# Orders, bank homes and the last stores of a deformable convolution with a mixture of experts, laid anew

## The chip, the cores and the metric

One core of a Trainium2 chip runs the kernel alone. The metric is the device time of one execution in microseconds, the median of several runs. All arithmetic is float32 (some matmul operands are float32r).

## The reference

The input x is (4, 64, 16, 16): four images of 64 channels and 256 pixels. What is computed:

```
n   = (x - mean_c(x)) / sqrt(var_c(x) + 1e-6)              # over the channels of a pixel
om  = conv3x3(n, w_off) + b_off                             # 27 channels: 9 taps x (dy, dx, mask)
s_k = bilinear(n, pixel + tap k + (dy_k, dx_k)) * sigmoid(mask_k)
x   = x + sum_k w_dcn[:, :, k] @ s_k                        # deformable convolution
t   = tokens of x (4 x 256 tokens of 64)
u   = (t - mean(t)) / sqrt(var(t) + 1e-5)
top2 of (u @ Wg + bg), softmax over the two -> weight of each of 8 experts
out = t + sum_e weight_e * (gelu(u @ W1[e] + b1[e]) @ W2[e] + b2[e])   # hidden width 256
```

## The kernel before, in words

The program has no loops over data in the usual sense. Each engine works through a hand-laid list of steps, PE_ORDER (TensorE), ACT_ORDER (ScalarE), DVE_ORDER (VectorE) and POOL_ORDER (GpSimd), lines 45 to 68. A step's name is a kind and numbers: `M2.3` is kind M, image 2, chunk 3. Every engine runs its list strictly in order; a step first waits on the semaphores of what it reads. How many increments it waits for is counted from the list of the producer: upto(step) (line 129) is the number of steps of that kind in the producer's list up to and including that step. So the order of a list also decides what a wait means.

PSUM is eight banks. HOMES gives each TensorE step that needs one bank its bank (home 0 to 7), PAIR_HOMES gives steps that need two a pair (pair n is banks 2n and 2n+1). take_bank and take_two (lines 860, 863) make a TensorE step wait until the step that had that bank before it has been read out.

The stages, in the order of the work:

- Head. VectorE computes the channel statistics and the normalised tokens (stats, xn); TensorE transposes them (xnT). Three copies leave each transposed image: xpl and xpu into the two halves of the padded image (lines 477 and 481 on ScalarE, 756 on VectorE), xq into a plain copy (485, 760). For images 2 and 3 the plain copy is turned: token_columns (line 449) writes it with x and y exchanged. conv (line 901) reads the padded image, twelve matmuls.
- Images 0 and 1 (DIRECT): omT transposes the offsets, VectorE makes positions, distances and hats (pos, dist, relu, haty), then products pr (line 634), which are the sampling matrices; T (line 947) transposes them, E copies them out of PSUM (line 526 on ScalarE, 811 on VectorE).
- Images 2 and 3 (SPREAD): R picks the offset rows, ScalarE and VectorE make hat rows (ay, tm, al, tl; hr), these are written to DRAM in three parts (write_rows, line 306; for image 2 from SyncE, for image 3 by GpSimd's step dw3) and come back spread over all partitions in five chunks of three DMAs per image (lines 355 and 358, all issued by SyncE). pd (line 645) multiplies a chunk in place.
- PA and PB (line 937) project an image with the convolution weights; ea and eb copy that out. M (line 963) multiplies projection and sampling matrix, chunk by chunk, and accumulates all nine taps in one bank. xr (line 672) adds the bank to x in the tile xc.
- Second norm: oT transposes x, st and lna normalise on VectorE, with the power -0.5 taken on GpSimd (rstdt), xT transposes back, xs copies. gate, top, idx and wd find the two experts of each token and their weights; wdT, wts, sp and ss spread the weights over partitions. sel0 on GpSimd (line 397, four selects) and selr0 on ScalarE make the constant that sp multiplies with. fold0 (line 593) makes the constant that sums two halves.
- Experts: half h is images 2h and 2h+1. Step H{h}.{j}.{c} is the first layer (line 1014), g the GELU on ScalarE (line 554), O{h}.{j} the second layer (line 1025), tmp{h}.{j} bias and weight on VectorE (line 839: one operand in PSUM, one in SBUF). j runs over four pairs of experts.
- The end: GpSimd sums tmp's over j into ya (steps ya, line 440, both operands and the result in SBUF). For half 0 the fold F0 (line 1033) sums the two partition halves of ya and waits for ya0.3. For half 1 the last pair is done in two token halves z: O1.3.z and tmp1.3.z; Fa1.z (line 1041) folds ya, which has j up to 2 (step ya1.2), F1.z (line 1047) adds the fold of tmp1.3.z. fin (line 846) adds a fold to xc, and SyncE stores xc:

```
359  sp.wait_ge(fin_ready, upto("fin0"))
360  sp.dma_start(out[0:2]..., xc[:, 0, :])
361  for z in range(NT):
363      sp.wait_ge(fin_ready, upto(f"fin1.{z}"))
364      sp.dma_start(out[2:4]...[:, part], xc[:, 1, part])
```

VectorE's last steps are fin0, fin1.0, fin1.1, in this order; TensorE's are F0, Fa1.0, Fa1.1, F1.0, F1.1.

Of the kernel before, what the change touches and what calls it, by code (L numbers as in the profile page):

```python
# [1088 lines left out]
```

## Time and profile before

| | us |
|---|---|
| median of 3 runs | 87.37 (87.21 to 88.03) |
| the profiled execution, its own time | 87.34 |
| its span, first to last instruction | 85.5 |
| TensorE matmuls busy | 79.6 (556 instructions) |
| VectorE busy | 64.3 |
| ScalarE busy | 47.6 |
| GpSimd busy | 21.7 |

The span is what the trace covers; the profiled execution's own time is 1.8 us more. The granted TensorE clock is 1.00 of full speed in the whole span (2.4 GHz). Matmuls are pipelined and their ends are modelled, so TensorE's busy time has its gaps partly covered. In the rows, PE is TensorE's matmuls, DVE VectorE, ACT ScalarE, POOL GpSimd, SPq the issues of SyncE; L12 is a line of the kernel.

### The profile page before, as it was taken

The numbers are of one execution on the slowest core, as the hardware profiler recorded it, in microseconds if no ns is written. First come the engines' busy times: TensorE is split into PE (matmuls) and PEld (weight loads), VectorE is DVE, ScalarE is ACT, GpSimd is POOL, SyncE is SP. The second block draws the span as 40 slices with busy tenths as digits, with TensorE's granted clock in tenths as the row PEclk, the third lists the DMA queues.
The fourth block names the chain that finished last, engine by engine and source line by source line (L and its number), as shares of the span: only waits on it lengthen the run. The fifth ranks groups of instructions, "written<-read, shape, count | busy, mean of one in ns | idle before, by whom it ended". The sixth has DMA issues, their size and how long they took to land.

```text
span 85.5 us, 1756 instructions
## 1 busy us (share of the span) xinstructions
PE 79.6 (93%) x556; PEld 46.8 (55%) x556; DVE 64.3 (75%) x196; ACT 47.6 (56%) x93; POOL 21.7 (25%) x39
## 2 busy tenths in 40 slices
PE   3997998999999999999999999999999999999940
PEld 3994653985776976665656363423454334234430
DVE  5995969999899999999999987897366355034730
ACT  4203798995987547502014793941399998364000
POOL 7964000002138853000300000601720014004700
PEclk9999999999999999999999999999999999999999
DMA  0540019803399999999997000000000000000022
GB/s 22 152 141 2 2 8 274 351 17 121 101 261 296 343 316 317 331 323 326 322 315 213 6 0 4 0 0 0 0 8 0 0 0 0 0 0 0 0 74 56
DMA packets 7192, 10.05 MB, mean 117 GB/s; under 512 B 1690, under 2 KB 3520, under 8 KB 7184
## 3 DMA queue, kind: packets, MB, share of 16 engines
q1 hardware_dynamic: 6848, 9.55, 37.3%
q0 software_dynamic: 192, 0.30, 1.1%
q8 instruction: 5, 0.08, 0.4%
q10 hardware_dynamic: 144, 0.10, 0.4%
q14 instruction: 3, 0.02, 0.1%
HBM read 9.08 MB, written 0.85 MB: 116 GB/s over the span
## 4 chain that ended last, share of the span: by engine, by line
PE 73%; DVE 15%; POOL 3%; issue 3%; POOLq 2%
PE banks L1014 17%; PE banks L1025 13%; PE banks L963 10%; PE banks L947 7%; DVE spread_hats L645 7%; PE banks L871 6%; PE banks L901 4%; PE banks L937 4%; DVE front L634 2%; PE banks L1005 2%; POOLq L151 2%; PE banks L887 1%; POOL ya L440 1%; PE banks L996 1%; PE banks L909 1%
## 5 line engine op out<-in xcount | busy, mean ns | idle before, releaser
L554 ACT ACTIVATE front<-banks,b_col 128x512 f32<-128x512 f32 x32 | 19.5, 691 | 7.6 <-PE banks L1014 5.4
L1014 PE MATMUL banks<-x2s,w_sb 64*128 64x512 f32 x64 | 15.2, 605 | 0.0
L1025 PE MATMUL banks<-front,w_sb 128*64 128x512 f32 (+1 forms) x72 | 14.6, 550 | 0.0
L839 DVE SCALAR_TENSOR_TENSOR spread_hats<-banks,b_col,spread 128x512 f32<-128x512 f32 (+1 forms) x9 | 6.2, 692 | 8.6 <-PE banks L1025 8.3
L634 DVE TENSOR_TENSOR front<-hats 128x512 f32<-128x512 f32 (+1 forms) x20 | 12.5, 674 | 0.1
L645 DVE TENSOR_TENSOR spread_hats<-spread_hats 128x1024 f32<-128x1024 f32 (+1 forms) x10 | 10.7, 1110 | 0.0
L372 POOL TENSOR_TENSOR rs<-ve,power 128x2 f32<-128x2 f32 (+1 forms) x6 | 4.9, 824 | 22.1 <-DVE ve L683 21.3
L526 ACT ACTIVATE front<-banks 128x512 f32<-128x512 f32 x17 | 9.3, 596 | 1.9 <-PE banks L947 1.9
L1025 PEld LDWEIGHTS banks<-front,w_sb 128*64 128x64 f32 x72 | 4.8, 136 | 8.3 <-issue 6.8
L1014 PEld LDWEIGHTS banks<-x2s,w_sb 64*128 64x128 f32 x64 | 6.1, 186 | 5.7 <-issue 2.5
L947 PE MATMUL banks<-ident,front 128*128 128x128 f32 x72 | 9.0, 276 | 0.0
L963 PE MATMUL banks<-front,proj 128*64 128x256 f32 x72 | 8.9, 386 | 0.0
L963 PE MATMUL banks<-spread_hats,proj 128*64 128x256 f32 x72 | 8.6, 383 | 0.2 <-DVE spread_hats L645 0.2
L947 PEld LDWEIGHTS banks<-ident,front 128*128 128x128 f32 x72 | 7.9, 142 | 1.3 <-ACT proj L491 0.4
L871 PE MATMUL banks<-ident 128*128 128x128 f32 x24 | 5.5, 428 | 1.4 <-POOL power L379 1.4
L963 PEld LDWEIGHTS banks<-spread_hats,proj 128*64 128x64 f32 x72 | 5.0, 137 | 3.3 <-DVE spread_hats L645 0.8
L963 PEld LDWEIGHTS banks<-front,proj 128*64 128x64 f32 x72 | 4.7, 136 | 2.9 <-issue 1.0
L871 PEld LDWEIGHTS banks<-ident 128*128 128x128 f32 x24 | 5.2, 331 | 1.4 <-POOL power L379 1.4
L440 POOL TENSOR_TENSOR ya<-ya,spread_hats 128x512 f32<-128x512 f32 x3 | 3.8, 1267 | 8.4 <-DVE spread_hats L839 8.4
L937 PE MATMUL banks<-wproj,xnt 64*128 64x256 f32 (+1 forms) x32 | 5.5, 441 | 0.2 <-issue 0.2
L312 POOL DMA_DIRECT2D hat_rows<-hrow x2 | 1.4, 717 | 16.8 <-DVE hrow L654 13.5
L440 POOL TENSOR_TENSOR ya<-spread_hats 128x512 f32<-128x512 f32 x2 | 2.5, 1267 | 10.8 <-DVE spread_hats L839 10.8
(130 smaller groups left out, 105.3 us busy)
## 6 DMA issues: line engine op xcount, KB each, us to landing
spread_hats<-hat_rows SPq DMA_DIRECT2D x24, 256.0 KB, 6.1
w_sb<-in_w SPq DMA_DIRECT2D x2, 512.0 KB, 4.2
spread_hats<-hat_rows SPq DMA_DIRECT2D x6, 128.0 KB, 6.6
wproj<-in_w_dcn SPq DMA_DIRECT2D x1, 288.0 KB, 3.3
xc<-in_x_ch SPq DMA_DIRECT2D x1, 256.0 KB, 4.8
hat_rows<-hrow SPq DMA_DIRECT2D x2, 128.0 KB
hat_rows<-hrow POOLq DMA_DIRECT2D x2, 128.0 KB, 3.6
xt<-in_x_tok SPq DMA_DIRECT2D x1, 192.0 KB, 2.5
```

The source lines that it names most:

```text
L440: pool.tensor_tensor(ya[:, h, :], so_far, tmp[:, h, j, :], ALU.add).then_inc(ya_ready, 1)
L526: act.activation(a_sb[:, k, :, :].rearrange("p s t -> p (s t)"), bank(f"T{d}.{k}"), ACT.Copy).then_inc(tap_saved["ACT"], 1)
L554: act.activation(hid[:, m % H_RING, half, c, :], two_banks(f"H{h}.{j}.{c}")[:, half * 512:(half + 1) * 512], ACT.Gelu, bias=b1_col[:, col: ...
L634: dve.tensor_tensor(at[:, u % AT_RING, j, 0:m, :].rearrange("p k (y x) -> p k y x", x=W), hats[:, i, j, k0:k0 + m, :].unsqueeze(3).broadca ...
L645: dve.tensor_tensor(spread_hats[:, i, 1:, k0:k0 + m, :], spread_hats[:, i, 1:, k0:k0 + m, :], spread_hats[:, i, 0, k0:k0 + m, :].unsqueeze ...
L839: dve.scalar_tensor_tensor(part(tmp[:, h, j, :]), part(bank(step_o)[:, :]), b2_col[:, j:j + 1], part(spread[:, h, j, :]), ALU.add, ALU.mul ...
L871: pe.matmul(home[:, 0:P], ident[:, :], ident[:, :], start=True, stop=True)
L937: last = pe.matmul(two_banks(step)[:, st * 512:st * 512 + cols.stop - cols.start], xnt[rows_, b, st * P:(st + 1) * P], wproj[rows_, cols], ...
L947: last = pe.transpose(bank(step)[:, st * HW + j * P:st * HW + (j + 1) * P], at[:, u % AT_RING, j, place, st * P:(st + 1) * P], ident[:, :])
L963: last = pe.matmul(home[st * O:(st + 1) * O, 0:HW], proj[:, b, st, k * O:(k + 1) * O], tap(b, k, st), start=(k == 0), stop=(step == LAST_M ...
L1014: last = pe.matmul(two_banks(step)[:, half * 512:(half + 1) * 512], w1_sb[rows_, j, c * P:(c + 1) * P], x2s[rows_, 2 * h:2 * h + 2, :], st ...
L1025: last = pe.matmul(part(bank(step)[O * half:O * half + O, :]), w2_sb[:, j + PAIRS * half, c, :], part(hid[:, (PAIRS * h + j) % H_RING, hal ...
```

## The change

All four lists are laid anew, and so are HOMES and PAIR_HOMES. In the lists some steps change engine: xpl0, E1.5, xs0, wts1 go from VectorE to ScalarE, xq2 from ScalarE to VectorE, and of the spread copies ss1.0 goes to ScalarE and ss1.1 to VectorE. sel0 moves behind rstdt1 on GpSimd. ya1.2 is gone from GpSimd; a new VectorE step yb1.2 adds tmp1.2 to ya in its place, and Fa1.z waits for it. F0 and fin0 become the last steps of TensorE and VectorE. The store of the last token half of images 2 and 3 is issued by ScalarE instead of SyncE. The two banks quoted are homes 0 and 3 of the new layout.

```diff
@@ -43,68 +43,68 @@
 BIG = LESS + 3 * TAPS * W
 
 PE_ORDER = (
-    "xnT0 conv0 xnT2 xnT1 omT0 xnT3 conv2 conv1 conv3 PB0 PA0 R2.1 R2.0 R3.1 omT1 T0.1 T0.0 R3.0 T0.3 T0.2 M0.0 PA2 PB1 M0.1 "
-    "T0.6 T0.7 T0.8 T0.5 T0.4 PA1 PB2 M0.2 M0.3 M0.4 T1.1 T1.0 T1.5 T1.4 T1.2 T1.3 PA3 oT0 M1.0 T1.7 T1.6 T1.8 M1.2 M1.1 M1.4 "
-    "M1.3 M2.0 PB3 oT1 M2.1 M2.3 M2.4 M2.2 xT0 xT1 M3.0 gate0 oT2 H0.1.0 H0.2.1 H0.0.0 H0.0.1 M3.1 M3.2 M3.4 M3.3 H0.2.0 H0.1.1 "
-    "oT3 wdT0 O0.0 sp0.1 sp0.0 O0.1 O0.2 xT2 xT3 H0.3.0 gate1 H0.3.1 H1.0.1 H1.0.0 H1.1.1 H1.1.0 wdT1 O0.3 sp1.1 sp1.0 H1.2.1 "
-    "H1.2.0 H1.3.1 H1.3.0 O1.0 O1.1 O1.2 O1.3.0 O1.3.1 F0 Fa1.0 Fa1.1 F1.0 F1.1 "
+    "xnT0 conv0 xnT3 xnT1 xnT2 omT0 conv3 conv1 conv2 PB0 PA0 PB3 PB1 R2.0 R3.1 R2.1 T0.0 T0.2 omT1 R3.0 T0.1 T0.3 PB2 PA1 M0.0 "
+    "T0.4 T0.5 T0.7 T0.6 T0.8 M0.1 M0.4 M0.2 M0.3 PA3 PA2 oT0 T1.0 T1.1 T1.2 T1.3 T1.5 T1.4 M1.0 T1.8 T1.7 T1.6 M1.4 M1.2 M1.3 "
+    "M1.1 M2.0 xT0 oT1 M2.3 M2.4 M2.1 M2.2 xT1 M3.0 gate0 oT2 H0.1.0 H0.0.1 H0.1.1 M3.2 M3.1 M3.3 M3.4 H0.0.0 H0.2.0 H0.2.1 oT3 "
+    "wdT0 O0.0 sp0.1 sp0.0 O0.1 O0.2 xT2 xT3 H0.3.1 gate1 H0.3.0 H1.0.0 H1.0.1 H1.1.1 H1.1.0 wdT1 H1.2.1 O0.3 sp1.0 sp1.1 O1.0 "
+    "H1.3.1 H1.2.0 H1.3.0 O1.1 O1.2 O1.3.1 O1.3.0 Fa1.0 Fa1.1 F1.0 F1.1 F0 "
 ).split()
 ACT_ORDER = (
-    "xpu0 xq0 om0 xpu2 xpl2 xpl1 xpu1 xpl3 xq1 xpu3 om2 tanhm0 abs0 xq2 om3 om1 eb0 ea0 tl2 tm2 ay2 al2 tl3 E0.1 E0.0 al3 E0.3 "
-    "tanhm1 ay3 E0.2 eb1 tm3 abs1 ea2 E0.6 E0.7 E0.5 E0.4 eb2 E0.8 ea1 E1.1 E1.0 E1.4 ea3 E1.2 E1.3 E1.6 E1.8 E1.7 eb3 xs1 "
-    "g0.1.0.1 g0.1.0.0 g0.0.0.1 g0.2.1.1 tanhd0 g0.0.1.0 g0.0.1.1 g0.0.0.0 g0.2.1.0 g0.2.0.1 selr0 g0.1.1.1 g0.1.1.0 g0.2.0.0 "
-    "ss0.0 xs2 xs3 g0.3.0.1 g0.3.0.0 g0.3.1.1 tanhd1 g1.0.1.0 g0.3.1.0 g1.0.1.1 g1.1.1.1 g1.0.0.0 g1.0.0.1 g1.1.0.1 g1.1.0.0 "
-    "g1.1.1.0 ss1.1 g1.2.1.0 g1.2.1.1 g1.2.0.0 g1.2.0.1 g1.3.0.1 g1.3.1.1 g1.3.1.0 g1.3.0.0 "
+    "xpu0 xpl0 xq0 om0 xpu3 xpl3 xpu1 xpl1 xpu2 xpl2 om3 abs0 xq1 om1 tanhm0 om2 eb0 ea0 eb3 eb1 ay2 al2 tm2 tl2 E0.0 al3 E0.2 "
+    "E0.1 tanhm1 ay3 E0.3 ea1 abs1 eb2 E0.4 tl3 E0.5 tm3 E0.8 E0.7 E0.6 ea3 ea2 E1.0 E1.1 E1.3 E1.2 E1.4 E1.5 E1.8 E1.6 E1.7 xs0 "
+    "xs1 g0.0.1.1 g0.1.1.0 g0.1.0.0 g0.1.0.1 g0.0.1.0 g0.1.1.1 selr0 tanhd0 g0.0.0.1 g0.0.0.0 g0.2.0.1 g0.2.0.0 g0.2.1.0 "
+    "g0.2.1.1 ss0.0 xs2 xs3 g0.3.1.1 g0.3.1.0 g0.3.0.0 g0.3.0.1 tanhd1 g1.0.0.1 g1.0.1.1 g1.0.1.0 g1.0.0.0 wts1 g1.1.0.1 "
+    "g1.1.1.1 g1.1.0.0 g1.1.1.0 g1.2.1.0 g1.2.1.1 ss1.0 g1.2.0.1 g1.3.0.0 g1.2.0.0 g1.3.1.0 g1.3.0.1 g1.3.1.1 "
 ).split()
 DVE_ORDER = (
-    "stats0 stats1 xn0 xpl0 xn2 xn1 xn3 base0 pos0 dist0 xq3 omlo2 relu0 haty0 omlo3 pr0.0.0 pr0.0.1 pr0.1.1 pr0.1.0 pos1 hr2.0 "
-    "hr2.2 hr2.1 pr0.3.1 pr0.3.0 pr0.2.1 hr3.0 dist1 pr0.4.0 pr0.4.1 pr0.2.0 relu1 hr3.2 haty1 hr3.1 pr1.0.1 pr1.0.0 pr1.2.0 "
-    "pr1.2.1 pr1.1.0 pr1.1.1 xr0 pr1.3.1 E1.5 pr1.3.0 pr1.4.1 st0 pr1.4.0 pd2.1 pd2.0 pd2.2 pd2.3 xr1 pd2.4 st1 lna0 lna1 pd3.0 "
-    "xs0 xr2 pd3.1 top0 pd3.2 pd3.3 pd3.4 idx0 wd0 xr3 st2 st3 wts0 lna2 lna3 ss0.1 tmp0.0 tmp0.1 tmp0.2 top1 idx1 wd1 wts1 "
-    "tmp0.3 ss1.0 fold0 tmp1.0 tmp1.1 tmp1.2 tmp1.3.0 tmp1.3.1 fin0 fin1.0 fin1.1 "
+    "stats0 stats1 xn0 xn1 xn3 xn2 base0 pos0 dist0 xq3 xq2 omlo3 relu0 haty0 omlo2 pr0.1.1 pr0.0.0 pr0.0.1 pr0.1.0 hr2.0 "
+    "pr0.2.0 hr2.1 pos1 hr2.2 pr0.2.1 pr0.4.0 dist1 pr0.3.1 pr0.3.0 relu1 pr0.4.1 haty1 hr3.0 hr3.2 hr3.1 pr1.1.0 pr1.0.1 "
+    "pr1.0.0 pr1.1.1 xr0 pr1.2.0 pr1.2.1 st0 pr1.3.1 pr1.4.0 pr1.3.0 pr1.4.1 lna0 pd2.1 pd2.0 pd2.2 pd2.3 xr1 pd2.4 st1 pd3.0 "
+    "lna1 xr2 pd3.1 top0 pd3.2 pd3.3 pd3.4 idx0 xr3 wd0 wts0 st2 st3 ss0.1 lna3 lna2 tmp0.0 tmp0.1 tmp0.2 fold0 top1 idx1 wd1 "
+    "ss1.1 tmp1.0 tmp0.3 tmp1.1 tmp1.2 yb1.2 tmp1.3.1 tmp1.3.0 fin1.0 fin1.1 fin0 "
 ).split()
 POOL_ORDER = (
-    "rows0 rstd0 rstd1 dw3 sel0 rstdt0 rstdt1 rstdt2 rstdt3 ya0.1 ya0.2 ya0.3 ya1.1 ya1.2 "
+    "rows0 rstd0 rstd1 dw3 rstdt0 rstdt1 sel0 rstdt2 rstdt3 ya0.1 ya0.2 ya1.1 ya0.3 "
 ).split()
 ORDERS = dict(PE=PE_ORDER, ACT=ACT_ORDER, DVE=DVE_ORDER, POOL=POOL_ORDER)
 HOMES = (
...
+        "xnT2 R3.0 M0.0 T1.1 T1.4 oT2 Fa1.0 F0 "
...
+        "conv3 T0.8 T1.3 M1.0 xT2 wdT1 O1.0 O1.3.1 Fa1.1 "
...
@@ -282,8 +282,8 @@
             sem(n) for n in ("lg_done", "diff_ready", "tanh_d_done", "wd_ready", "wdT", "spread_done"))
         wt_ready = dict(ACT=sem("wt_act"), DVE=sem("wt_dve"))
         spread_saved = dict(ACT=sem("spread_act"), DVE=sem("spread_dve"))
-        h_done, h_ready, y_done, tmp_ready, ya_ready, fold_done, fin_ready, stored = (
-            sem(n) for n in ("h_done", "h_ready", "y_done", "tmp_ready", "ya_ready", "fold_done", "fin_ready", "stored"))
+        h_done, h_ready, y_done, tmp_ready, ya_ready, yb_ready, fold_done, fin_ready, stored = (
+            sem(n) for n in ("h_done", "h_ready", "y_done", "tmp_ready", "ya_ready", "yb_ready", "fold_done", "fin_ready", "stored"))
 
         def saved(sems, step):
 
@@ -358,10 +358,8 @@
                         sp.dma_start(spread_hats[:, i, 1 + s, taps, :], down).then_inc(there, 16)
             sp.wait_ge(fin_ready, upto("fin0"))
             sp.dma_start(out[0:2].rearrange("b c t -> (b c) t"), xc[:, 0, :]).then_inc(stored, 16)
-            for z in range(NT):
-                part = slice(z * P, (z + 1) * P)
-                sp.wait_ge(fin_ready, upto(f"fin1.{z}"))
-                sp.dma_start(out[2:4].rearrange("b c t -> (b c) t")[:, part], xc[:, 1, part]).then_inc(stored, 16)
+            sp.wait_ge(fin_ready, upto("fin1.0"))
+            sp.dma_start(out[2:4].rearrange("b c t -> (b c) t")[:, 0:P], xc[:, 1, 0:P]).then_inc(stored, 16)
             sp.wait_ge(stored, 16 * (1 + NT))
 
         @block.gpsimd
@@ -553,6 +551,9 @@
                     col = (j + PAIRS * half) * HC + c
                     act.activation(hid[:, m % H_RING, half, c, :], two_banks(f"H{h}.{j}.{c}")[:, half * 512:(half + 1) * 512], ACT.Gelu,
                                    bias=b1_col[:, col:col + 1]).then_inc(h_ready, 1)
+
+            act.wait_ge(fin_ready, upto("fin1.1"))
+            act.dma_start(out[2:4].rearrange("b c t -> (b c) t")[:, P:], xc[:, 1, P:]).then_inc(stored, 16)
 
         @block.vector
         def _(dve):
@@ -838,6 +839,10 @@
                     part = tokens(n[2]) if len(n) == 3 else lambda flat: flat
                     dve.scalar_tensor_tensor(part(tmp[:, h, j, :]), part(bank(step_o)[:, :]), b2_col[:, j:j + 1], part(spread[:, h, j, :]),
                                              ALU.add, ALU.mult).then_inc(tmp_ready, 1)
+                elif kind == "yb":
+                    dve.wait_ge(ya_ready, upto("ya1.1"))
+                    dve.wait_ge(tmp_ready, upto("tmp1.2"))
+                    dve.tensor_tensor(ya[:, 1, :], ya[:, 1, :], tmp[:, 1, 2, :], ALU.add).then_inc(yb_ready, 1)
                 elif kind == "fin":
                     dve.wait_ge(fold_done, upto("F" + step[3:]))
                     dve.wait_ge(xr_ready, upto(f"xr{2 * b}", f"xr{2 * b + 1}"))
@@ -1036,7 +1041,7 @@
                     take_bank(step, (fin_ready, upto("fin" + step[2:])))
                     part = slice(n[1] * P, (n[1] + 1) * P)
                     pe.wait_ge(fold_ready, 1)
-                    pe.wait_ge(ya_ready, upto(f"ya{b}.{PAIRS - 2}"))
+                    pe.wait_ge(yb_ready, 1)
                     for i in range(2):
                         pe.matmul(bank(step)[i * O:(i + 1) * O, part], fold[:, :], ya[:, b, i * HW:(i + 1) * HW][:, part],
                                   start=True, stop=False)
```

## Rows read from the trace of the kernel before

**Rows 1.** The page's part 4: the chain that ended last, shares of the span.

```profile
PE 73%; DVE 15%; POOL 3%; issue 3%; POOLq 2%
```

**Rows 2.** Timeline of TensorE: start, us, line, matmuls; in brackets idle before, and releaser.

```profile
7.92 1.06 PE L901 MATMUL banks<-xpad,woff 128*32 128x256 f32 x12 [0.56 <-DVE xpad L756]
...
14.02 0.81 PE L937 MATMUL banks<-wproj,xnt 64*128 64x320 f32 x4 [0.23 <-issue]
...
39.06 0.30 PE L972 MATMUL banks<-ident,xc 64*128 64x64 f32 x2 [0.16 <-DVE xc L673]
...
43.33 1.08 PE L963 MATMUL banks<-spread_hats,proj 128*64 128x256 f32 x8 [0.21 <-DVE spread_hats L645]
```

**Rows 3.** Timelines of ScalarE and VectorE, copies of the head.

```profile
7.39 0.38 ACT L481 ACTIVATE xpad<-banks 64x256 f32<-64x256 f32 x1 [4.74 <-PE banks L887]
...
13.04 0.63 ACT L485 ACTIVATE xnt<-banks 128x256 f32<-128x256 f32 x1
...
12.06 0.65 DVE L760 COPY xnt<-banks 128x256 f32<-128x256 f32 x1 [0.73 <-ACT xpad L481]
```

**Rows 4.** Chain of waits, 22 to 28 us: start, us, what, count.

```profile
22.25 2.33 PE banks L947 x20
24.58 1.17 PE banks L937 x8
25.75 2.31 PE banks L963 x20
```

**Rows 5.** Line 358's two issues from 38.1 to 39.4 us, and their landing.

```profile
L358 SPq DMA_DIRECT2D spread_hats<-hat_rows x2: 599/600/600, 38.2 to 38.8; - x2
...
DMA to landing us min/median/max: 7.2/7.8/8.3
```

**Rows 6.** Timeline of VectorE, 47.41 to 48.4 us.

```profile
47.32 1.22 DVE L645 TENSOR_TENSOR spread_hats<-spread_hats 128x1024 f32<-128x1024 f32 x1
```

**Rows 7.** VectorE's products and GpSimd's selects around 28 us; line 634 over the span.

```profile
27.10 2.21 DVE L634 TENSOR_TENSOR front<-hats 128x512 f32<-128x512 f32 x2
...
27.86 0.92 POOL L397 TENSOR_SCALAR_AFFINE_SELECT spread<-spread 48x512 f32<-48x512 f32 x1
...
L634 DVE TENSOR_TENSOR front<-hats x20: 405/681/1155, 14.4 to 33.0; 128x512 f32<-128x512 f32 x16, 128x256 f32<-128x256 f32 x4
```

**Rows 8.** Chain of waits, 54 to 61 us.

```profile
54.37 1.87 PE banks L1025 x8
...
56.90 3.58 PE banks L1025 x16
```

**Rows 9.** Chain of waits, from 77 us.

```profile
77.26 0.76 DVE spread_hats L839
...
78.09 1.27 POOL ya L440
...
81.23 0.66 PE banks L1041 x8
```

**Rows 10.** Timelines of TensorE and VectorE, the last sums and additions.

```profile
80.49 0.60 PE L1033 MATMUL banks<-ya,fold 128*64 128x256 f32 x4
...
81.69 0.64 PE L1047 MATMUL banks<-spread_hats,fold 128*64 128x128 f32 x8
...
81.14 0.42 DVE L846 TENSOR_TENSOR xc<-banks,xc 128x256 f32<-128x256 f32 x1
82.14 0.51 DVE L846 TENSOR_TENSOR xc<-banks,xc 128x128 f32<-128x128 f32 x2 [0.58 <-PE banks L1047]
```

**Rows 11.** Timeline of SyncE, the last two issues.

```profile
82.46 1.48 SPq L364 DMA_DIRECT2D out<-xc  x2
```

**Rows 12.** Line 839, all: duration ns, least, median, most.

```profile
L839 DVE SCALAR_TENSOR_TENSOR spread_hats<-banks,b_col,spread x9: 484/750/752, 58.1 to 80.7; 128x512 f32<-128x512 f32 x7, 128x256 f32<-128x256 f32 x2
```

**Rows 13.** Line 593, its two copies; timeline of GpSimd from 70 us.

```profile
L593 DVE COPY fold<-ident x2: 192/250/308, 71.2 to 71.5; 64x64 f32<-64x64 f32 x2
...
70.17 1.27 POOL L440 TENSOR_TENSOR ya<-ya,spread_hats 128x512 f32<-128x512 f32 x1 [7.54 <-DVE spread_hats L839]
```

More of the change, by code:

```diff
@@ L71 @@
     (
-        "xnT3 R2.1 R3.0 T0.6 T1.8 Fa1.1 "
+        "xnT2 R3.0 M0.0 T1.1 T1.4 oT2 Fa1.0 F0 "
     ),
     (
-        "conv1 omT1 T0.2 T0.7 T1.7 O0.2 "
+        "xnT3 T0.3 T0.5 oT0 oT1 M3.0 wdT0 O0.1 O1.1 "
     ),
     (
-        "T0.1 T0.4 T1.0 oT0 xT1 oT3 O1.3.0 F0 "
+        "xnT1 omT1 T1.0 T1.8 xT3 O0.3 O1.3.0 "
     ),
     (
-        "R3.1 T0.5 T1.2 T1.6 O0.0 "
+        "conv3 T0.8 T1.3 M1.0 xT2 wdT1 O1.0 O1.3.1 Fa1.1 "
     ),
     (
-        "conv0 omT0 conv3 T1.5 M1.0 oT1 M3.0 wdT0 O0.1 O1.0 "
+        "xnT0 omT0 conv2 R3.1 T1.2 T1.6 xT1 oT3 "
     ),
     (
-        "conv2 R2.0 T0.3 T1.4 xT0 oT2 xT3 Fa1.0 "
+        "conv0 conv1 R2.0 T0.2 T0.7 T1.5 xT0 O0.0 "
     ),
     (
-        "xnT0 xnT1 T0.0 M0.0 T1.3 M2.0 xT2 O0.3 O1.2 "
+        "R2.1 T0.1 T0.4 T1.7 O1.2 "
     ),
     (
-        "xnT2 T0.8 T1.1 wdT1 O1.1 O1.3.1 "
+        "T0.0 T0.6 M2.0 O0.2 "
     ),
@@ L97 @@
     (
-        "PB1 PA1 PA3 PB3 H0.1.0 H0.0.1 H0.2.0 sp0.1 gate1 H1.1.1 H1.2.1 H1.3.0 "
+        "PB0 PB1 H0.3.1 H1.1.0 sp1.0 "
     ),
     (
-        "PB0 gate0 H0.0.0 H0.3.0 H1.0.0 sp1.0 H1.3.1 "
+        "PA0 PB2 H0.1.0 H0.2.0 sp0.1 gate1 H1.0.1 H1.3.0 "
     ),
     (
-        "PA2 PB2 H0.3.1 H1.1.0 sp1.1 "
+        "PA3 H0.0.1 H0.0.0 H1.0.0 H1.2.1 H1.3.1 "
     ),
     (
-        "PA0 H0.2.1 H0.1.1 sp0.0 H1.0.1 H1.2.0 "
+        "PB3 PA1 PA2 gate0 H0.1.1 H0.2.1 sp0.0 H0.3.0 H1.1.1 sp1.1 H1.2.0 "
     ),
```

## Prediction

> **What bounds the kernel now.** I read the page first: the reader should see that TensorE carries 73% of the chain that ended last, five times VectorE's share [rows 1]. So only three things can move the time: where TensorE idles, how much it drains between its array shapes, and what follows its last matmul. Next I read TensorE's own timeline for rows with idle time. After the warm-up there are four up to the last sums: 0.56, 0.23, 0.16 and 0.21 us, together 1.16 us [rows 2]. Then I read the chain of waits over the last microseconds. TensorE waits there for GpSimd's second addition of images 2 and 3; the sums, three adds on VectorE and two stores from SyncE follow [rows 9 to 11]. The profiled execution took 87.34 us, 1.8 us more than its span of 85.5 us, and the median of the runs is 87.37 us, so a sum made on the profile carries over to the median. About 1% (0.87 us) is what a measurement of this kernel can tell from no change.
>
> The matmuls are the same 556 in both kernels, so I replayed the new orders by hand: each step starts when its engine is free and its last wait is over, with the duration of the same step in the profile before. Semaphores cost what the rows show between neighbours, 0.03 to 0.15 us.
>
> **Head, up to about 14 us.** xpl0 moves from VectorE, where it ran beside xpu0, to ScalarE behind xpu0; such a copy takes 0.38 us there [rows 3]. conv0 needs both, so it starts about 0.4 us later than 7.92. The other side of the trade is the turned copy xq2, 0.63 us on ScalarE; before, the projection PA0 came late behind it (the 0.23 us row). It goes to VectorE, where a turned copy takes 0.65 us [rows 3], right behind xq3, and is over by 13.0 us, before TensorE is through the convolutions. My replay puts PB0 0.27 us later than before and PA0 level. Head: 0. The bounds are +0.4 (conv0's delay is never given back) and -0.8 (it is given back and both idle rows, 0.56 and 0.23, go).
>
> **Middle, 14 to 50 us.** Before, VectorE was the late engine here: oT1 waited for xr1 (0.16) and M3.0 for pd3.0 (0.21). Two things help VectorE: the GpSimd selects of sel0 move out of 26 to 31 us, where two products took 2.21 us together instead of 1.4 [rows 7], and E1.5 (0.69 us) goes to ScalarE. TensorE now runs almost without a wait from PB0 on, so its times add up from the pace of the same steps: two PA or PB take 1.2 us, five T 2.3, two and a half M chunks 2.3 [rows 4]. PB0 at 13.4; four projections, 2.2; R and omT steps with four T, 4.1; PB2 and PA1, 1.3: M0.0 at 21.0. M0.0, 1.0; five T, 2.3; the rest of M0, 3.3: PA3 at 27.6. PA3, PA2 and oT0, 1.5; six T, 2.8; M1.0, 1.0; three T, 1.5; the rest of M1, 3.0: M2.0 at 37.3 us, as before, but with PB3 (0.5 us and two changes of array shape) already behind it. What is late next is the DMA. The second of the last two issues of image 3's fourth chunk left at 38.8 us and landed 8.3 us later, at 47.1 to 47.2 us [rows 5], and its product pd3.3 started at 47.32 [rows 6]: there was 0.1 us of slack. A stream that starts no earlier (hr2.2, the last part to be written, now stands behind one more product and pos1; estimated 0.3 us later) keeps pd2.3 and pd3.3 from moving forward, so of about 1.0 us won by VectorE I keep 0.6 at the first hidden-layer step behind M3. The bounds are 0 (the DMA gives nothing) and -1.2 (no DMA wait). sel0 now lies beside pd3.0 to pd3.2; in the replay the products start first and the selects wait, cost 0, and up to 0.9 if two products are held as the two were before.
>
> **Hidden layers, 50 to 75 us.** The new order breaks the block H1.2 to H1.3 twice: O0.3 stands between H1.2.1 and the rest, and O1.0 stands between sp1 and H1.3.1. TensorE pays for each change of array shape. The eight matmuls of an O behind another kind took 1.87 us; the sixteen behind the spread took 3.58, which leaves 1.71 for the second O: a change is worth 0.16 us [rows 8]. Two more changes are 0.3 us. wdT1 and H1.2.1 wait some 0.1 us for GELUs that are queued in another order. Sum +0.4; bounds +0.2 and +1.0 (many of ScalarE's releases come within 0.15 us of their need). wts1 on ScalarE (0.6 us) is hidden behind O0.3. So O1.1 starts 0.2 us earlier than before: 0 - 0.6 + 0.4.
>
> **The tail, where the change is decided.** Let A be the start of tmp1.1, 77.26 in the profile before [rows 9]; O1.1 to O1.3 keep their pace, so both kernels can be counted from A. Before: ya1.1 from A+0.83 to A+2.10, ya1.2 behind tmp1.2, the partial sums from A+3.97 [rows 9]; fin1.0 over at 82.43 (half of the two, 82.14 + 0.29), A+5.17 [rows 10]; SyncE's two last stores issued one behind the other from 82.46 [rows 11]; the end of the span at 85.54, A+8.28. From fin1.0's end to the span's end it is 3.1 us: two issues, a landing, the closing.
>
> After: ya1.2 is gone from GpSimd and yb1.2 stands on VectorE between tmp1.2 (ends A+2.47) and tmp1.3. As a VectorE addition of two 128x512 SBUF tiles it costs 0.68 us, the median of the products [rows 7]. But GpSimd now runs ya0.3 (1.27 us) directly behind ya1.1, from A+2.10 to A+3.37, for tmp0.3 and ya0.2 are long there. The rows show what such a pair does. Two products that began beside a select (27.86 to 28.78) took 2.21 us instead of 1.4, and the second ended at 29.32, 0.54 us after that select ended: they stood until GpSimd let go [rows 7]. Against it, tmp steps beside ya steps never took more than 0.752 us [rows 12]; but they read one operand from PSUM. And the SBUF copy that began beside ya0.3 at 71.17 took 0.31 us against 0.19 for its twin, and ended with it [rows 13], so ya holds such work too. I take the held value, since yb1.2 is like the products: it ends at A+3.37+0.54 = A+3.91 (free: A+3.19). The Trainium skill's page "SBUF — State Buffer", section "SBUF: two separate sides", says that VectorE with two SBUF inputs and a GpSimd instruction that reads SBUF exclude each other for a whole instruction, whoever starts first going first; by that rule yb1.2 is held too, and no row has just this pair.
>
> The chain then runs on VectorE: tmp1.3.1 and tmp1.3.0 at 0.48 each (the half form, [rows 12]), over at A+4.77; F1.0 starts 0.14 later, A+4.91; fin1.0 began 0.45 us after F1.0 (81.69 and 82.14) and takes 0.29 [rows 10]: A+5.65. Now F0: it has the bank of Fa1.0, so it waits for fin1.0 (0.12), takes 0.60 and hands to fin0 (0.04), 0.42 [rows 10]: A+6.83. SyncE's program is unchanged in its first wait, which is for fin0; fin0 is now the third addition, so both of SyncE's stores are issued behind it, one after the other, as behind fin1.0 before. The store given to ScalarE leaves before these and shortens nothing. 3.1 us as before: A+9.93. The tail is 1.65 us longer, of which 0.72 hangs on the held yb1.2; without that it is 0.95 longer. Before, F0 and its store lay under GpSimd's ya1.2; that cover is gone.
>
> Sum: -0.2 + 1.65 = +1.45 us on 87.34: **88.8 us**, slower by 1.7%.
>
> **The rivals.**
> 1. yb1.2 isn't held (it gets the SBUF port first, or addition against addition does not collide). For: it starts only 0.3 us after ya0.3 does, and no tmp was held. Against: the two products and the copy. Then -0.2 + 0.95 = +0.75: 88.1 us.
> 2. Faster than before: the laid order removes TensorE's waits in head and middle, since turned copies, selects and VectorE's order are all better placed. It is one mechanism, TensorE's stream closing up, and it decides against the tail from 0.95 us (free yb1.2) or 1.65 us (held). Its most: the four idle rows, 1.16, and as much again in starts that modelled ends hide (estimate) = 2.3, less 0.3 for the two changes: -2.0 + 0.95 = -1.05, so 86.3 us. For it: VectorE loses 0.8 us less to GpSimd and 0.69 to E1.5. Against it: the chunk that lands 0.1 us before its use, and conv0's late start.
> 3. The middle is worse: products beside sel0 are held, or chunks land later because the rows are written later. 0.9 us on M3 and all behind it: +1.45 + 0.9 = 89.7 us.
> That the ScalarE store doesn't do what it says is part of the forecast, not a rival.
>
> **How the numbers follow.** Forecast 42% (88.8, own range 88.1 to 89.5), rival 1 30% (87.4 to 88.7), rival 2 14%, rival 3 14%. Slower by over 1% means above 88.2: 0.39 of the forecast's 0.42, 0.12 of rival 1's 0.30, all 0.14 of rival 3: 0.65. Faster by over 1%, below 86.5: 0.08, over half of rival 2. The rest, 0.27, is within 1%. The range leaves out most of rival 2 and the far end of rival 3: 87.2 to 89.7.
>
> **What would show it.** Right: fin0 is the last VectorE instruction, about 0.75 us behind F0's start, and two SyncE issues follow it; yb1.2 lasts 1.2 to 1.5 us and ends some 0.5 us behind ya0.3; conv0 starts near 8.3; the first H1 work after M3 comes about 0.6 us sooner than before. Wrong: yb1.2 at 0.7 us (rival 1); tmp1.1 starting before 76 us (rival 2); products of 1.6 us between 41 and 47 us, or idle VectorE there waiting for DMA (rival 3).

## The result and the profile after

The kernel after takes 88.47 us (median of six runs, 87.87 to 89.22), the kernel before beside it 87.30 us (86.53 to 88.03). The ratio is 1.0129, interval 1.0081 to 1.0178: slower by 1.17 us, where +1.45 was forecast. The medians, here and below, are of all runs; the ratios, each to the kernel before run beside it, leave out runs more than 1.5% above the shortest of the same kernel, and the profiles of e3 and e7 are of two such long runs. The profiled execution of after took 87.87 us, the shortest of its six; its span is 85.9 us against 85.5. So the two profiles differ by 0.53 us only; the sums below say what the rest may be.

The page of after, part 1 (busy us, share, instructions) and the shares of the chain that ended last [rows 1]:

```profile
PE 78.8 (92%) x556; PEld 46.1 (54%) x556; DVE 63.9 (74%) x194; ACT 48.8 (57%) x96; POOL 22.0 (26%) x38
...
PE 67%; DVE 23%; issue 4%; POOL 2%; ACT 0%; DVEq 0%
```

TensorE has less of the chain, VectorE more: 23% instead of 15%. Where that is, TensorE's timeline begins to tell [rows 2]:

```profile
7.75 1.06 PE L906 MATMUL banks<-xpad,woff 128*32 128x256 f32 x12 [0.92 <-ACT xpad L475]
...
10.14 2.84 PE L906 MATMUL banks<-xpad,woff 128*32 128x256 f32 x36 [0.16 <-issue]
...
42.20 0.41 PE L983 MATMUL banks<-ident,xn 128*128 128x128 f32 x2 [0.57 <-DVE xn L820]
...
80.80 0.74 PE L1046 MATMUL banks<-ya,fold 128*64 128x128 f32 x8 [0.64 <-DVE ya L845]
...
82.33 0.65 PE L1038 MATMUL banks<-ya,fold 128*64 128x256 f32 x4 [0.17 <-DVE xc L851]
```

The waits ahead of PA0, oT1 and M3.0 (0.23, 0.16, 0.21) are gone. In their place conv0 waits 0.92 for xpl0 on ScalarE, xT1 0.57 for image 1's second norm, Fa1.0 0.64 for yb1.2 and F0 0.17 for fin1.0. Behind xT1's wait stand the chain of waits and the timelines of GpSimd and VectorE:

```profile
39.69 1.61 POOL rs L370
41.30 0.03 issue
41.33 0.03 DVE xn L820
```

```profile
39.52 1.22 DVE L646 TENSOR_TENSOR spread_hats<-spread_hats 128x1024 f32<-128x1024 f32 x1
41.33 0.73 DVE L820 TENSOR_SCALAR xn<-banks,mv,rs 128x128 f32<-128x128 f32 x2 [0.59 <-POOL rs L370]
...
39.69 1.60 POOL L370 TENSOR_TENSOR rs<-ve,power 128x2 f32<-128x2 f32 x1 [8.47 <-DVE ve L684]
```

The power of image 1 (rstdt1) is 128x2 numbers and took 0.69 us before. It now begins 0.17 us behind the product pd3.0, takes 1.60 us and ends 0.55 us behind it (41.29 and 40.74). The prediction didn't see this hold.

A little later VectorE waits for a chunk of image 3 [rows 6]:

```profile
46.90 1.83 DVE L646 TENSOR_TENSOR spread_hats<-spread_hats 128x1024 f32<-128x1024 f32 x2 [0.45 <-DMA spread_hats<-hat_rows]
```

In the chain of the hidden layers the two second-layer steps that now stand alone, O0.3 and O1.0, cost 1.87 us each as the first of a kind did before; the pair O1.1, O1.2 shows what a step in a row costs, 3.61 for two [rows 8]:

```profile
67.69 1.87 PE banks L1030 x8
...
70.21 1.87 PE banks L1030 x8
...
74.86 3.61 PE banks L1030 x16
```

The tail, in the chain of waits [rows 9, 10]; the issue pieces between are left out:

```profile
78.49 0.76 DVE spread_hats L840
...
79.34 1.32 DVE ya L845
...
80.80 0.74 PE banks L1046 x8
81.55 0.41 PE banks L1052 x4
...
81.98 0.30 DVE xc L851
...
82.33 0.68 PE banks L1038 x4
...
83.03 0.42 DVE xc L851
```

And the timelines of GpSimd and of the queues of ScalarE and SyncE there [rows 11]:

```profile
78.83 1.27 POOL L438 TENSOR_TENSOR ya<-ya,spread_hats 128x512 f32<-128x512 f32 x1
...
82.53 0.35 ACTq L556 DMA_DIRECT2D out<-xc  x1
...
83.48 0.36 SPq L360 DMA_DIRECT2D out<-xc  x1
83.89 0.43 SPq L362 DMA_DIRECT2D out<-xc  x1
```

yb1.2 lasts 1.31 us and ends at 80.65, 0.55 behind ya0.3. F0 and fin0 are last; fin0 is over at 83.455, and both issues of SyncE follow it. ScalarE's store left 0.95 us ahead of them.

For comparing executions, the profiles of all kernels of this study were cut at the same four places. The columns: start of the first transposition (xnT0); from there to the first M of image 3 (M3.0), and, again from xnT0, to tmp1.1 (A of the prediction); from A to the end of the last addition; from there to the span's end (called the closing below); the profiled execution's own time. All in us. before, e8, e10 and e11 have the old layout of the lists, the others the new one.

| kernel | xnT0 | to M3.0 | to A | A to last fin | last fin to end | own time |
|---|---|---|---|---|---|---|
| before | 6.72 | 36.61 | 70.54 | 5.39 | 2.89 | 87.34 |
| after | 6.39 | 36.15 | 70.38 | 6.68 | 2.49 | 87.87 |
| e1_ya03_first | 6.39 | 36.59 | 70.83 | 6.06 | 2.48 | 87.70 |
| e2_f0_first | 6.72 | 36.76 | 70.99 | 5.72 | 2.81 | 88.04 |
| e3_both | 6.39 | 37.37 | 71.77 | 5.10 | 2.91 | 87.98 |
| e4_lna1_first | 6.39 | 38.30 | 72.54 | 6.69 | 2.48 | 89.90 |
| e5_store_back | 6.39 | 36.16 | 70.41 | 5.10 | 3.22 | 86.92 |
| e6_rows_first | 6.39 | 36.85 | 71.62 | 5.10 | 2.87 | 87.78 |
| e7_st1_first | 6.72 | 37.46 | 72.52 | 5.10 | 2.25 | 88.51 |
| e8_before_yb | 6.39 | 36.41 | 70.30 | 5.58 | 2.25 | 86.78 |
| e9_after_fewer | 6.72 | 36.19 | 70.43 | 6.69 | 2.47 | 88.11 |
| e10_before_fewer | 6.55 | 36.38 | 70.28 | 5.45 | 2.79 | 86.86 |
| e11_before_store | 6.46 | 36.38 | 70.27 | 5.40 | 2.63 | 86.57 |
| e12_head | 6.72 | 36.09 | 70.32 | 5.10 | 2.44 | 86.39 |

The start differs by up to 0.33 us between executions with the same head. A to the last addition hardly does: it is 6.68 to 6.69 in the three profiles with the tail of after, and 5.10 in the five with the tail of e3.

### The profile page after: what moved, and what is told of

It reads as the page before. It is cut to its first block, busy times and chain, and to the rows that moved or that the text cites. A ratio compares the mean times of both kernels' runs of the same rounds, so it can differ in the third digit from the quotient of the medians.

```text
span 85.9 us, 1754 instructions
## 1 busy us (share of the span) xinstructions
PE 78.8 (92%) x556; PEld 46.1 (54%) x556; DVE 63.9 (74%) x194; ACT 48.8 (57%) x96; POOL 22.0 (26%) x38
## 4 chain that ended last, share of the span: by engine, by line
PE 67%; DVE 23%; issue 4%; POOL 2%; ACT 0%; DVEq 0%
PE banks L1019 17%; PE banks L1030 15%; PE banks L968 10%; DVE spread_hats L646 6%; PE banks L952 5%; PE banks L906 5%; PE banks L942 4%; DVE front L635 3%; POOL rs L370 2%; DVE ya L845 2%; PE banks L1010 2%; PE banks L892 1%; PE banks L1001 1%; DVE xn L820 1%; PE banks L983 1%
## 5 line engine op out<-in xcount | busy, mean ns | idle before, releaser
L635 DVE TENSOR_TENSOR front<-hats 128x512 f32<-128x512 f32 (+1 forms) x20 | 11.7, 631 | 0.0
L370 POOL TENSOR_TENSOR rs<-ve,power 128x2 f32<-128x2 f32 (+1 forms) x6 | 6.1, 1021 | 21.5 <-DVE ve L684 20.7
L524 ACT ACTIVATE front<-banks 128x512 f32<-128x512 f32 x18 | 9.8, 598 | 1.0 <-PE banks L952 0.9
L527 ACT ACTIVATE x2s<-banks 128x256 f32<-128x256 f32 x4 | 1.4, 382 | 10.4 <-PE banks L983 10.4
L832 DVE COPY spread<-banks 128x1024 f32<-128x1024 f32 x2 | 2.4, 1224 | 4.9 <-PE banks L1010 4.8
L876 PE MATMUL banks<-ident 128*128 128x128 f32 x24 | 4.8, 387 | 1.4 <-POOL power L377 1.4
L876 PEld LDWEIGHTS banks<-ident 128*128 128x128 f32 x24 | 4.6, 298 | 1.4 <-POOL power L377 1.4
```

Source lines behind the costliest of these rows:

```text
L370: pool.tensor_tensor(dst, src, power[:, 0:src.shape[1]], ALU.pow).then_inc(ready, 1)
L524: act.activation(a_sb[:, k, :, :].rearrange("p s t -> p (s t)"), bank(f"T{d}.{k}"), ACT.Copy).then_inc(tap_saved["ACT"], 1)
L635: dve.tensor_tensor(at[:, u % AT_RING, j, 0:m, :].rearrange("p k (y x) -> p k y x", x=W), hats[:, i, j, k0:k0 + m, :].unsqueeze(3).broadca ...
L876: pe.matmul(home[:, 0:P], ident[:, :], ident[:, :], start=True, stop=True)
```

## The experiments

**The two parts of the tail.** In the first, ya0.3 is put back ahead of ya1.1 on GpSimd, so that it is over long before yb1.2.

```diff
 POOL_ORDER
-ya0.1 ya0.2 ya1.1 ya0.3
+ya0.1 ya0.2 ya0.3 ya1.1
```

> The kernel after with one swap in GpSimd's list: ya0.3 stands ahead of ya1.1, so it runs near 74 us and not beside yb1.2. Theory (VectorE's addition of two SBUF tiles is held by GpSimd's addition): yb1.2 falls from 1.31 to 0.69 us, Fa1.0 starts some 0.6 us sooner behind tmp1.1, and the time falls by 0.5 to 0.6 us. Rival (yb1.2 is slow by itself, since it adds in place into ya): yb1.2 stays at 1.3 us and the time is unchanged within 0.2.

Median 87.81, ratio to before 1.0079 (1.0048 to 1.0109). VectorE's timeline has yb1.2 at its free length:

```profile
79.80 0.69 DVE L845 TENSOR_TENSOR ya<-ya,spread_hats 128x512 f32<-128x512 f32 x1
```

The same instruction takes 0.69 us without GpSimd beside it and 1.31 with it; the last addition comes 0.62 us earlier from A, the median is 0.66 lower. The ratios, 1.0079 and 1.0129, differ by 0.4 us only and their intervals overlap, so the trace is the firm evidence here.

In the second, F0 and fin0 go back ahead of the last sums; F0 takes another bank, so that it need not wait for fin1.0.

```diff
 PE_ORDER
-Fa1.0 Fa1.1 F1.0 F1.1 F0
+F0 Fa1.0 Fa1.1 F1.0 F1.1
 DVE_ORDER
-tmp1.3.0 fin1.0 fin1.1 fin0
+tmp1.3.0 fin0 fin1.0 fin1.1
```

> The kernel after with F0 and fin0 ahead of the sums of half 1 on TensorE and VectorE, as before the change (F0 gets home 4, so that it doesn't share Fa1.0's bank); yb1.2 stays beside ya0.3. Theory (F0 and fin0 at the very end put 0.12 + 0.65 + 0.46 us and both of SyncE's stores behind fin1.0): fin1.1 becomes the last addition at about the time it has now, fin0 is 1 us earlier, and the time falls by 0.6 to 1.0 us. Rival (the end is set by yb1.2 and by the landing of the last store, so F0's place is free): unchanged within 0.2 us.

Median 87.85, ratio 1.0024 (0.998 to 1.0067). From the timeline of all engines, F0, fin0 and SyncE's two stores:

```profile
81.19 0.65 PE L1038 MATMUL banks<-ya,fold 128*64 128x256 f32 x4
...
82.30 0.41 DVE L851 TENSOR_TENSOR xc<-banks,xc 128x256 f32<-128x256 f32 x1
...
82.74 0.36 SPq L360 DMA_DIRECT2D out<-xc  x1
...
83.24 1.40 SPq L362 DMA_DIRECT2D out<-xc  x1
```

The last addition moves 0.96 us forward, of which the closing gives 0.32 back (2.81 for 2.49); the median is 0.62 lower, by the ratios 0.9.

The third has both edits.

> Both edits: ya0.3 ahead of ya1.1, and F0 and fin0 ahead of the sums of half 1. Theory: the two terms add, since the one shortens the way to Fa1.0 and the other what follows F1.1: 1.1 to 1.5 us below the kernel after, so about level with the kernel before or 0.3 us under it. Rival (the two hide each other, one wait takes the place of the other): no more than the larger of the two alone.

Median 86.96, ratio 0.9924 (0.9887 to 0.996): 0.8% faster than before, and below both kernels. From A to the last addition the two parts add up, 0.62 and 0.96 to 1.58. From A to the end it is 8.02 us; after has 9.17, before 8.28. Its M3.0 came late (37.37), so only its tail is read here. Timelines of TensorE, VectorE, SyncE and ScalarE:

```profile
81.38 0.60 PE L1038 MATMUL banks<-ya,fold 128*64 128x256 f32 x4
81.81 0.61 PE L1046 MATMUL banks<-ya,fold 128*64 128x128 f32 x8
...
80.73 0.69 DVE L845 TENSOR_TENSOR ya<-ya,spread_hats 128x512 f32<-128x512 f32 x1
...
82.57 0.36 SPq L360 DMA_DIRECT2D out<-xc  x1
83.07 1.49 SPq L362 DMA_DIRECT2D out<-xc  x1
...
83.29 0.35 ACTq L556 DMA_DIRECT2D out<-xc  x1
```

F0 runs while VectorE adds, and the first store leaves 0.7 us ahead of the last. But SyncE's second issue now takes 1.49 us.

**The stores.** The version e3 with the last half stored from SyncE again (the change's edit of the two queues undone):

```diff
-            sp.wait_ge(fin_ready, upto("fin1.0"))
...
+            for z in range(NT):
...
-            act.wait_ge(fin_ready, upto("fin1.1"))
```

> The version with both tail moves undone (median 86.96), and the last half of images 2 and 3 stored from SyncE again, as its third store. Theory (ScalarE's issue keeps a third issue off SyncE's queue): in the tail of that version SyncE's second issue began at 83.07 and ScalarE's could begin behind the last addition at 83.26, so on SyncE the third issue stands 0.2 to 0.4 us later: a median of 87.1 to 87.4. If the long second issue there (1.49 us, against 0.43 in the kernel after) stands ahead of the third one, up to 1.2 us: 88.1. Rival (the landing of the first two stores sets the end anyway): 86.9 to 87.0.

Median 87.29, ratio 0.9992 (0.9952 to 1.0032). The closing is 3.22 us against 2.91, and the timeline of SyncE has the last two issues, 1.33 and 0.43 us, one behind the other:

```profile
81.71 1.80 SPq L364 DMA_DIRECT2D out<-xc  x2
```

The same part alone in the kernel before:

```diff
-            for z in range(NT):
...
+            sp.wait_ge(fin_ready, upto("fin1.0"))
...
+            act.wait_ge(fin_ready, upto("fin1.1"))
+            act.dma_start(out[2:4].rearrange("b c t -> (b c) t")[:, P:], xc[:, 1, P:]).then_inc(stored, 16)
```

> The kernel before with one part of the change alone: the last half of images 2 and 3 stored from ScalarE. Theory (in the layout before SyncE's third issue began 0.39 us behind its second and took 1.09 us, because a fetch of 16 KB of instructions stood in the DMA engines; ScalarE can issue behind the last addition): 0.3 to 0.6 us faster, 86.7 to 87.05. Rival (the fetch delays whichever store is behind it, and the end is where the last store lands): 87.2 to 87.4.

Median 86.79 beside 87.30, ratio 0.9964 (0.9921 to 1.0007), closing 2.63 against 2.89. Both pairs of profiles say 0.3 us and the medians 0.3 to 0.5, but the interval of this one just reaches no change, and those of e3 and e5 overlap. Nor is the store's queue all that differs: e3, e6, e7 and e12 have the same tail and the same stores, and their closings are 2.25 to 2.91 us; e8, with three stores from SyncE, also closes in 2.25. So it isn't shown that ScalarE's store pays where fin1.1 is the last addition. In the kernel after fin1.1 isn't the last, and there that store was over first.

The long issues stand beside a transfer of kind instruction. The DMA queues of before and of after, each from SyncE's first store to the end (packets, MB, share):

```profile
q1 hardware_dynamic: 432, 0.26, 22.1%
q8 instruction: 1, 0.02, 2.0%
```

```profile
q1 hardware_dynamic: 288, 0.20, 25.9%
q10 hardware_dynamic: 95, 0.04, 6.0%
```

One 16 KB packet of instructions lies among the stores of before (82.29 to 83.55), and SyncE's last issue there lasts from 82.85 to 83.93. In after that packet was over at 82.82, ahead of SyncE's stores, and no issue took over 0.43. Eight profiles have a long issue (0.82 to 1.49 us); each began 0.29 to 0.56 us into such a packet and ended 0.37 to 0.40 us behind it. Two issues of SyncE that began 0.17 and 0.20 us into one were as short as elsewhere, and ScalarE's issues took 0.35 whatever lay beside them. And in thirteen of the fourteen profiles the span ends 1.59 to 1.62 us behind the end of SyncE's last issue (not in e11: 2.48). The landings of the stores tell more: in all fourteen the span ends 0.40 us behind the last landing of a store. In e2, e3, e6, e7, e11 and e12 the store that lands last is ScalarE's. Its issue was short, yet it landed 1.46 to 2.12 us behind the end of that issue in these six, against 1.20 in after: the other queue made the issue short, but not the landing. So the end is set by the last landing, and SyncE's issues, a packet of instructions where it falls among the stores, and the landing go into it. No run moved the packet by itself.

**yb1.2 alone.** The kernel before, with ya1.2 taken from GpSimd and yb1.2 put between tmp1.2 and tmp1.3.0:

```diff
 POOL_ORDER
-ya0.3 ya1.1 ya1.2
+ya0.3 ya1.1
 DVE_ORDER
-tmp1.2 tmp1.3.0 tmp1.3.1
+tmp1.2 yb1.2 tmp1.3.0 tmp1.3.1
```

> The kernel before with one part of the change alone: the third sum of images 2 and 3 on VectorE between its second-last and its last multiplication, where no GpSimd sum stands beside it (the last GpSimd sum ends 0.4 us ahead). Theory (GpSimd's sum of 1.27 us, ended at 81.08, was what the last products waited for): VectorE's takes 0.69 us, ends near 80.5, the last product moves 0.3 to 0.5 us ahead: a median of 86.85 to 87.05 where the kernel before has 87.34. Rival (the last multiplication, pushed back by the sum, and TensorE's own order give it back): 87.3 or more. If the sum is held even here: 1.3 us and 87.5 or more.

Median 87.21 beside 87.25, ratio 1.0018 (0.9978 to 1.0059): the rival was right. TensorE's timeline shows why:

```profile
80.41 0.65 PE L1037 MATMUL banks<-ya,fold 128*64 128x256 f32 x4 [0.32 <-DVE spread_hats L839]
```

yb1.2 took 0.69 us as expected, but it pushed tmp1.3.0 back, and F0 has the bank that tmp1.3.0 reads: F0 comes at A+3.72 instead of A+3.22, and the last addition at A+5.58 instead of A+5.39. From A to the end its profile is 0.45 us shorter all the same, since no packet lay among its stores and the closing was 2.25. In this run the third sum on VectorE brought nothing; with F0 in another bank it was not run.

**The middle.** The normalisation of image 1 ahead of pd3.0, so that the power isn't beside a product:

```diff
 DVE_ORDER
-st1 pd3.0 lna1
+st1 lna1 pd3.0
```

> The kernel after with lna1 ahead of pd3.0 on VectorE. In the profile after, rstdt1 on GpSimd took 1.60 us instead of 0.69 and ended 0.55 us behind pd3.0, and xT1 on TensorE came 0.75 us late. Theory (pd3.0 holds GpSimd's power): rstdt1 falls to about 0.7 us and xT1 starts 0.6 to 0.9 us sooner behind st1; but pd3.0 then starts 0.8 to 1.6 us later and M3.0 waits for it instead, so the time falls by 0.3 us at most and may rise by 0.8. Rival (rstdt1 is slow for another reason, such as its start beside the transfers): rstdt1 stays above 1.3 us.

Median 88.9, ratio 1.0155 (1.0109 to 1.02), 0.43 above after. The power took 0.70 us, so it was the product that had held it. But pd3.0 then began beside sel0 and was held itself (VectorE's timeline), and M3.0 waited for it:

```profile
42.87 1.68 DVE L646 TENSOR_TENSOR spread_hats<-spread_hats 128x1024 f32<-128x1024 f32 x1
```

From oT1 to M3.0 it is 4.74 us, in after 4.39: by these two profiles the held power is the cheaper of the two. The ratios, 1.0155 and 1.0129, don't show it, as their intervals overlap.

The statistics of image 1 ahead of the short product, in the version e3:

```diff
 DVE_ORDER
-pd2.3 xr1 pd2.4 st1
+pd2.3 xr1 st1 pd2.4
 PE_ORDER
-M2.3 M2.4 M2.1 M2.2
+M2.3 M2.1 M2.4 M2.2
```

> The version with both tail moves undone (median 86.96), and the statistics of image 1 ahead of the short fifth product of image 2, the TensorE group that needs that product one place later. Theory (the full 1.22 us product right behind the statistics holds GpSimd's small power operation, 1.60 instead of 0.69 us): the power now stands beside the short product (0.69 us) and ends before or with it, the normalisation of image 1 doesn't wait, and the normalised tokens of image 1 come 0.5 us sooner wherever the transfers are not late: a median of 86.5 to 86.8. Rival (late transfers set this stretch): 86.9 to 87.1.

Median 87.18, ratio 0.9971 (0.9936 to 1.0006), no better than e3. The power began beside the short product, took 1.07 us and again ended 0.55 us behind it (42.19 and 41.64). So the short product holds the power as well, and the first half of the theory is wrong. Whether late transfers covered a gain is not shown: VectorE waited 2.9 us for them in this profile, more than in any other.

Those waits are in every profile of the new layout with all its transfers: 0.3 to 1.7 us, and 2.4 and 2.9 in e3 and e7, where those of the old layout have 0 to 0.4. What VectorE waited for between 30 and 50 us (total, times, longest), in before and in e5:

```profile
DVE xn L819 <- POOL rs L372: 0.2, 1, 0.2
```

```profile
DVE spread_hats L645 <- DMA spread_hats<-hat_rows: 0.6, 1, 0.6
```

The next run was to make the rows of image 2, and with them all transfers, earlier.

```diff
 ACT_ORDER
-eb0 ea0 eb3 eb1 ay2 al2 tm2 tl2
+eb0 ea0 eb3 ay2 al2 tm2 tl2 eb1
 DVE_ORDER
-pr0.0.1 pr0.1.0 hr2.0 pr0.2.0 hr2.1 pos1 hr2.2
+pr0.0.1 hr2.0 pr0.1.0 hr2.1 hr2.2 pr0.2.0 pos1
 PE_ORDER
-R2.0 R3.1 R2.1
+R2.0 R2.1 R3.1
```

> The version with both tail moves undone (median 86.96), and the rows of image 2 made earlier: on VectorE the three steps of these rows stand ahead of two products, on ScalarE their four copies ahead of one projection copy, on TensorE their two small products side by side. The first transfer of the spread rows should be issued at 20.2 to 20.5 instead of 21.1. Theory (in most runs of the new layout the products wait for late transfers: 0 to 1.7 us ahead of the fourth product of image 2 in five profiles): these waits go or shrink by 0.6 to 0.9 us, and the median falls to 86.3 to 86.7. Rival (the transfers end when they do because the memory is busy, whenever they start, or the waits are peculiar to the profiled executions): 86.9 to 87.1, or more where the products pushed back hold up the first T copies.

Median 87.32, ratio 1.0054 (1.0018 to 1.009). It didn't do what it was made for: the last row was ready at 18.39 instead of 18.80, but the first transfer was issued at 21.02 instead of 21.10, and the products pushed back made M0.0 0.65 us later (21.09 for 20.43). The median is above both ranges, as the rival's last clause allows for products pushed back, and the run says nothing on the transfers.

So a third of the transfers was left out instead, in both kernels:

```diff
-                    for s in range(ST):
+                    for s in range(1):
...
-                dve.wait_ge(hats_spread[b, q], 16 * (1 + ST))
-                dve.tensor_tensor(spread_hats[:, i, 1:, k0:k0 + m, :], spread_hats[:, i, 1:, k0:k0 + m, :],
+                dve.wait_ge(hats_spread[b, q], 16 * 2)
+                dve.tensor_tensor(spread_hats[:, i, 1:, k0:k0 + m, :], spread_hats[:, i, 0, k0:k0 + m, :].unsqueeze(1).broadcast_to([P, ST, m, HW]),
```

> The kernel after with ten of the thirty spread transfers left out (the second copy of the rows of images 2 and 3), and the products of these images made from the first part twice, so that instructions, sizes and waits stay and only the values of these images are other ones. Theory (in most runs of the new layout the products of images 2 and 3 come too late because the transfers do: VectorE waited 0.3 to 2.9 us for them in eight profiles of it): the waits go, the median falls from 88.47 to 87.5 to 87.9, and the runs lie closer together. Rival (late transfers are a matter of single executions and the loss lies in the tail alone): 88.2 to 88.6.

> The kernel before with the same ten transfers left out. Theory (in the layout before the products come some 0.5 us later, so that the transfers are ahead of them in most runs): 87.0 to 87.3, where the kernel before has 87.25 to 87.34. Rival (both layouts are held by the transfers alike): 86.6 to 86.8.

After fell to 87.95 (87.73 to 88.26), before to 86.81 (ratios 1.0105, 1.0051 to 1.0158, and 0.9955, 0.9916 to 0.9993). In the profile of e9 VectorE's waits for transfers are gone:

```profile
DVE xn L820 <- POOL rs L370: 0.6, 1, 0.6
DVE logit L692 <- PE banks L993: 0.2, 1, 0.2
```

Both medians are 0.5 us lower with fewer transfers. The ratios make that 0.2 us for after, with overlapping intervals, and 0.4 for before, where the interval nearly reaches no change. What is clear is that the difference between the kernels stays: 1.14 us with fewer transfers, 1.17 with all. So the transfers are not what sets after behind before, though the runs of after did draw together, from 1.35 us between shortest and longest to 0.53. The two profiles without such waits differ by 1.25 us in the span: 0.17 in the start, 0.15 from xnT0 to A, 0.92 from A on (6.69 + 2.47 against 5.45 + 2.79). That is near the 1.14 of the medians, and three quarters of it is the tail.

**The head.** xpl0 back on VectorE, in the version e3:

```diff
 ACT_ORDER
-xpu0 xpl0 xq0
+xpu0 xq0
 DVE_ORDER
-xn0 xn1 xn3
+xn0 xpl0 xn1 xn3
```

> The version with both tail moves undone (median 86.96), and the first lower copy of image 0 back on VectorE, where the kernel before has it, between the normalisations of images 0 and 1. Theory (the first convolution began 1.36 us behind the first normalised tokens in the new layout, and 1.0 to 1.2 us in the old one; the start of the chain to the first products moves with it): the first convolution 0.3 us sooner and a median of 86.6 to 86.8. Rival (the stretch behind it is held by the products on VectorE, to which the copy is added again): 86.9 to 87.2.

Median 87.02, ratio 0.9987 (0.994 to 1.0033). conv0 began 1.20 us behind xnT0 instead of 1.36 to 1.56, and M1.0 24.56 behind it instead of 24.71 to 24.94. The copy's place costs 0.2 to 0.4 us up to there; at A the profiles of e12 and after are level (70.32 and 70.38), and the run is no faster than e3.

## Why the prediction was right, and where its steps were not

The forecast of 88.8 us stands 0.33 above what was measured. The mechanism that decides it, the longer tail, is the one that the runs show. That the number came so near is in part luck: the tail was overrated by 0.76 us, and the gain ahead of it, forecast at 0.2, was in the two profiles without late transfers (e9, e10) a loss of 0.15.

- *The held addition.* Forecast yb1.2 at 1.2 to 1.5 us, ending 0.54 behind ya0.3, worth 0.72. Measured 1.31 and 0.55, and e1 got 0.62 back from A and 0.66 in the median. Rival 1 is out. One reading behind the term was loose: the two products of [rows 7] were not both held by the select of 27.86; each stood beside a select of its own and ended 0.54 us behind it (27.72 and 28.26, 28.78 and 29.32). The Trainium skill's rule that was cited (the page "SBUF — State Buffer", section "SBUF: two separate sides") holds for this pair: in after the GpSimd sum began first (78.83, VectorE's 79.34), and the VectorE sum was over only when it had ended (80.65 and 80.11).
- *F0 and fin0 last, both SyncE stores behind them.* Forecast the end of fin0 at A+6.83; it came at A+6.68. e2 shows this part at 0.64 us by itself.
- *The closing: the step that failed.* "3.1 us as before" from that addition to the end took a stretch of before whose last issue stood 1.09 us beside a packet of instructions. In after that packet came ahead of SyncE's stores, the issue took 0.43, and the stretch 2.49 us. That is 0.62 of the 0.76 us by which the tail was overrated (+0.89 measured, +1.65 forecast).
- *Middle.* Forecast -0.6. To M3.0 the profile of after gains 0.46 on that of before, 0.2 to 0.3 on the three others of the old layout. DMA was late next, as said (0.45 at 46.90), but what cut the gain most was, as far as the profile shows, the held power, 0.57 us ahead of xT1; no run lifted that hold and left the rest alone. I had counted the selects as the only GpSimd work that moves into the products. The trace of before had a mild case: the power of image 0, begun at 33.21 beside a short product (33.03 to 33.46), took 0.83 us instead of 0.69 and ended 0.58 us behind that product.
- *Hidden layers.* Forecast +0.4; from M3.0 to A it is 0.3 longer (34.23 for 33.93 in the rows of after and before). The sum up to A, forecast at -0.2, is -0.16 against the profile of before and +0.1 against the others.
- *Head.* Forecast 0: late by 0.2 to 0.4 in conv0, and at A nothing of it is seen (e12).
- *Rival 3.* Its sign was there, VectorE idle for transfers and, in six profiles of the new layout though not in that of after, products of 1.6 to 1.7 us between 42 and 49 us. The difference between the kernels is the same without late transfers (e9, e10), so it doesn't lie there; what the held products cost was not measured by itself. Rival 2, the closing up of TensorE's stream, didn't come: tmp1.1 began at 76.77, not before 76, and what was won up to M3.0 was nearly gone at A.

Left open: whether and why the kernel before gains from fewer transfers (0.5 us in the median), though no profile of the old layout shows more than 0.4 us of waiting for them. Its shortest runs are alike with and without them (86.25 and 86.26 us), so a gain would be in executions that weren't profiled.

## What to carry to other kernels

When work is moved from GpSimd to VectorE, look at what GpSimd then does next: the addition was cheaper on VectorE (0.69 for 1.27 us), and lost all of it because the GpSimd step that closed up began 0.5 us ahead of it. A step that only needs a bank is still chained to whoever reads that bank: F0 was late twice by that, 0.17 us behind fin1.0 in the change and 0.32 behind tmp1.3.0 in e8. And a stretch taken whole from a profile, such as the last 3 us, should be opened first: 0.6 us of it belonged to a packet of instructions that falls elsewhere in the next kernel.
